# Two-layer attention block: layer 0's gate matrix rounded during attention and turned by a DMA; bf16 weight copies made DRAM to DRAM

**Profile.** One profiled execution on the slowest core, in us unless ns is written; L12 is line 12 of the kernel. 1 busy time (PEld: TensorE's weight loads), 2 busy tenths in 40 slices (PEclk: granted clock), 3 DMA queues, 4 the chain that ended last, 5 costly groups with the idle time before them and its releaser, 6 DMA issues. The chain is left out here.

```text
span 4486.8 us, 69276 instructions; the slowest of 8 cores (4427.5 to 4486.8 us)
## 1 busy us (share of the span) xinstructions
PE 3741.6 (83%) x21683; PEld 1639.7 (37%) x21946; DVE 2266.5 (51%) x3840; ACT 2128.1 (47%) x2400; POOL 636.0 (14%) x801
## 2 busy tenths in 40 slices
PE   3788679999899988089467866686999999999998
PEld 1344323333333333034232323232444444444443
DVE  4555356666666654266675637662333333333333
ACT  2566478888888887011354535453222222222222
POOL 1000111222112121000335313441000000000000
PEclk8899889999999999599796978688999999999999
DMA  9777646565656563647510122013422122222212
GB/s 215 241 218 229 215 154 197 167 206 175 191 163 195 158 188 96 172 146 229 150 62 26 52 93 81 25 47 91 141 73 64 55 71 64 66 60 64 73 43 61
DMA packets 421272, 562.61 MB, mean 125 GB/s; under 512 B 234264, under 2 KB 325400, under 8 KB 405656
## 3 DMA queue, kind: packets, MB, share of 16 engines
q1 hardware_dynamic: 389176, 431.27, 32.2%
q0 software_dynamic: 31744, 126.89, 9.9%
HBM read 359.96 MB, written 178.20 MB: 120 GB/s over the span
## 5 line engine op out<-in xcount | busy, mean ns | idle before, releaser
L881 ACT ACTIVATE b_ex<-b_sc 128x1024 bf16<-128x1024 f32 x1024 | 1008.2, 1023 | 187.9 <-PE b_sc L784 91.5
L807 PE MATMUL b_oo<-b_ex,b_v 128*128 128x512 bf16 (+8 forms) x2384 | 610.5, 347 | 36.6 <-issue 17.1
L2006 PE MATMUL g_pgu<-g_wg,g_xq 128*128 128x512 fp8e4 x2048 | 485.5, 380 | 20.7 <-DMA g_wu<-h_wu 20.1
L2074 DVE TENSOR_TENSOR g_gu<-g_pgu,g_sg 128x512 f32<-128x512 f32 x256 | 176.6, 690 | 625.3 <-PE g_pgu L2006 625.1
L2006 PE MATMUL g_pgu<-g_wu,g_xq 128*128 128x512 fp8e4 x2048 | 484.9, 380 | 0.7 <-DVE g_gu L2074 0.7
L2045 ACT ACTIVATE g_sg<-g_pgu,g_sga 128x512 f32<-128x512 f32 x256 | 175.7, 687 | 631.2 <-PE g_pgu L2006 629.7
L2019 PE MATMUL g_pd<-g_wd,g_hT 128*128 128x512 fp8e4 x2048 | 449.5, 380 | 5.1 <-DMA g_hT<-g_hq 5.1
L768 PE MATMUL b_sc<-b_q,b_k 64*128 64x512 bf16 (+3 forms) x2432 | 414.0, 358 | 38.1 <-DVE b_t L898 28.9
L624 POOL COPY b_strip<-b_ex 128x320 bf16<-128x320 bf16 (+2 forms) x352 | 190.7, 542 | 926.7 <-ACT b_ex L881 887.1
L2006 PEld LDWEIGHTS g_pgu<-g_wg,g_xq 128*128 128x128 bf16 x2048 | 200.5, 98 | 263.8 <-issue 23.3
L2019 PEld LDWEIGHTS g_pd<-g_wd,g_hT 128*128 128x128 bf16 x2048 | 200.8, 98 | 248.7 <-issue 8.6
(11 more groups left out here) (225 smaller groups left out, 5290.8 us busy)
## 6 DMA issues: line engine op xcount, KB each, us to landing
h_t<-b_rsb SPq DMA_DIRECT2D x32, 768.0 KB, 10.3
b_t<-h_t SPq DMA_DIRECT2D x32, 768.0 KB, 7.0
a_x<-x SPq DMA_DIRECT2D x32, 512.0 KB, 10.0
q_w<-wg POOLq DMA_DIRECT2D x16, 1024.0 KB, 7.9
h_qk<-a_qk SPq DMA_DIRECT2D x64, 256.0 KB, 5.7
h_v<-a_v SPq DMA_DIRECT2D x16, 1024.0 KB, 15.8
q_w<-wu POOLq DMA_DIRECT2D x16, 1024.0 KB, 7.3
q_w<-wd POOLq DMA_DIRECT2D x16, 1024.0 KB, 8.2
```

The lines of the kernel that those rows point to most:

```text
L807: ins = pe.matmul(o_[:, a:b], tab[:, ci * 192 + 64 * h:ci * 192 + 64 * h + 128], ex[u % NA][:, h * 512 + a:h * 512 + b], start=(v % 16 == ...
L881: a.activation(ex[u % NA][:], sc[u % 2][:], AT.Exp, scale=0.125).then_inc(ex_ok, 1)
L2006: ins = pe.matmul(pgu[bank][:], xqT[G % 2][:, k * 512 + r * 128:k * 512 + (r + 1) * 128], w_[:, k * INNER + c * 512:k * INNER + (c + 1) * ...
L2074: v.tensor_tensor(gu[:, c * 512:(c + 1) * 512], pgu[2 * (n % NB) + 1][:], sg[n % 3][:], ALU.mult).then_inc(gu_ok, 1)
```

**Starting point.**

| | us |
|---|---|
| time, median of 3 (range) | 4501.34 (4496.25 to 4632.18) |
| the profiled execution: time / span of its slowest core | 4488.28 / 4486.8 |
| spans of the 8 cores | 4427.5 to 4486.8 |
| PE busy / DVE busy / ACT busy / POOL busy | 3741.6 / 2266.5 / 2128.1 / 636.0 |
| ACT `b_ex` (attention's exponentials), busy | 1008.2 |
| HBM read / written, MB | 359.96 / 178.20 |

**Reference program.**

```python
x = hidden_states                                  # [16, 2048, 1024] fp32
# layer 0: softmax attention with relative positions, times a gate
xn = layernorm(x)
s = attention(xn, Wq, Wk, Wv, rel_k, rel_v) @ Wo.T + bo
rhs_scale = maximum(max(abs(rhs), axis=0), 1e-12) / 127        # rhs [1024, 1024]
q_rhs = clip(round(rhs / rhs_scale), -127, 127)
g = silu((q_lhs @ q_rhs) * lhs_scale * rhs_scale)  # q_lhs: xn rounded the same way, by rows
x = x + s * g
# layer 1: linear attention (features of degree 2), times a feed-forward gate
xn = layernorm(x)
s = linear_attention(xn @ Wq.T, xn @ Wk.T, xn @ Wv.T) @ Wo.T
g = silu(bitlinear(silu(bitlinear(xn, w_gate)) * bitlinear(xn, w_up), w_down))
out = x + s * g
```

**Change tried.** During attention the transposed matrix `rhst` is fetched in four chunks of two column blocks, in pairs 2, 5, 8 and 11; VectorE takes the maxima and rounds each chunk in units 60 to 62, and GpSimd's queue stores it to DRAM as bf16. In pair 12 GpSimd's queue gets four casting DRAM-to-DRAM transfers (`wo`, `wqk2`, `wv2`, `wo2`) and the store of the scales. The gate stage loads `wo`, turns `h_rq` with one DMA transpose on SP's queue and reads the scales; layer 1 loads its weights as bf16 on SP's queue, for both sequences.

```diff
+RPAIR = (2, 5, 8, 11)
+QITEM = []
+for _P in range(16):
+    QITEM += WITEM[3 * _P:3 * _P + 3]
+    if _P in RPAIR:
+        QITEM.append(("rhst", WCH * RPAIR.index(_P)))
...
@@ phase_attn @@
+        R_AT = {60: 0, 61: 1, 62: 2}
...
                 def keep(n):
-                    nm, o = WITEM[n]
-                    g.wait_ge(w8_ok, n + 1)
-                    g.dma_start(out=d[f"h_{nm}8"].ap()[:, o:o + WCH], in_=w8[n % 2][:]).then_inc(w8_st[n % 2], 16)
+                    nm, o = QITEM[n]
+                    if nm == "rhst":
+                        j = o // WCH
+                        g.wait_ge(rq_ok, j + 1)
+                        g.dma_start(out=AP(d["h_rq"].ap().tensor, 2 * j * 128 * D, [[D, 128], [128 * D, 2], [1, D]]),
+                                    in_=wc[:].rearrange("p (k c) -> p k c", c=D)).then_inc(rq_st, 16)
+                    else:
+                        g.wait_ge(w8_ok, w8s(n))
+                        g.dma_start(out=d[f"h_{nm}8"].ap()[:, o:o + WCH], in_=w8[n % 2][:]).then_inc(w8_st[n % 2], 16)
                     if n + 2 < NW:
                         fetch(n + 2)
...
                         if v in (8, 14, 36):
-                            keep(3 * P + (8, 14, 36).index(v))
+                            keep(first(P) + (8, 14, 36).index(v))
+                        if v == 63 and P in RPAIR:
+                            keep(first(P) + 3)
+                        if v == 20 and P == RPAIR[-1] + 1:
+                            for nm in ("wo", "wqk2", "wv2", "wo2"):
+                                g.dma_start(out=d["h_" + nm].ap(), in_=d[nm].ap()).then_inc(cw_st, 16)
+                            g.dma_start(out=AP(d["h_rs"].ap().tensor, 0, [[1, 128], [128, NK], [1, 1]]),
+                                        in_=AP(rcol, 0, [[NK, 128], [1, NK], [1, 1]]),
+                                        allow_slow_non_contiguous=True).then_inc(rc_st, 16)
...
+                def rounded(n, step):
+                    r = QITEM[n][1] // WCH
+                    if step == 0:
+                        v.wait_ge(wf_ld[n % 2], 16 * (n // 2 + 1))
+                        v.tensor_reduce(rcol[:, 2 * r:2 * r + 2], wf[n % 2][:].rearrange("p (k c) -> p k c", c=D), AX.X,
+                                        ALU.max, apply_absolute_value=True)
+                        v.drain()
+                        v.tensor_scalar(rcol[:, 2 * r:2 * r + 2], rcol[:, 2 * r:2 * r + 2], 1e-12, 1.0 / 127.0, ALU.max,
+                                        ALU.mult)
+                        v.drain()
+                        v.reciprocal(rinv[:, 2 * r:2 * r + 2], rcol[:, 2 * r:2 * r + 2])
+                    elif step == 1:
+                        v.drain()
+                        for k in range(2):
+                            v.tensor_scalar(wf[n % 2][:, k * D:(k + 1) * D], wf[n % 2][:, k * D:(k + 1) * D],
+                                            rinv[:, 2 * r + k:2 * r + k + 1], MAGIC, ALU.mult, ALU.add)
+                    else:
+                        v.drain()
+                        v.tensor_scalar(wc[:], wf[n % 2][:], MAGIC, None, ALU.subtract).then_inc(rq_ok, 1)
+                        v.drain()
...
                     if P < NP and k in W_AT:
-                        ternary(3 * P + W_AT[k][0], W_AT[k][1])
+                        ternary(first(P) + W_AT[k][0], W_AT[k][1])
+                    if P in RPAIR and k in R_AT:
+                        rounded(first(P) + 3, R_AT[k])
@@ phase_gate @@
-            def pool_prog(g):
-                for k in range(NK):
-                    g.dma_start(out=wo[:, k * D:(k + 1) * D], in_=d["wo"].ap()[:, k * D:(k + 1) * D]).then_inc(w_ld, 16)
-            blk.gpsimd(pool_prog)
...
-                s.dma_start(out=rst[:], in_=d["rhst"].ap()).then_inc(r_ld, 16)
-                s.dma_start(out=rsw[:], in_=d["rhsw"].ap()).then_inc(b_ld, 16)
+                s.dma_start(out=wo[:], in_=d["h_wo"].ap()).then_inc(w_ld, 16)
+                group(0)
                 s.dma_start(out=bo[:], in_=AP(d["bo"].ap().tensor, 0, [[0, 128], [1, D]])).then_inc(b_ld, 16)
-                group(0)
-                group(1)
+                s.dma_start_transpose(out=rq[:].rearrange("p (k c) -> p k c", c=D), in_=d["h_rq"].ap()).then_inc(r_q, 16)
+                s.dma_start(out=rmul[:], in_=AP(d["h_rs"].ap().tensor, 0, [[0, 128], [1, D]])).then_inc(r_bc, 16)
                 for g in range(3):
                     tile(g)
-                s.wait_ge(r_max, 1)
-                s.dma_start(out=AP(d["h_rs"].ap().tensor, 0, [[1, 128], [128, NK], [1, 1]]),
-                            in_=AP(rcol, 0, [[NK, 128], [1, NK], [1, 1]]), allow_slow_non_contiguous=True).then_inc(r_wr, 16)
-                s.wait_ge(r_wr, 16)
-                s.dma_start(out=rmul[:], in_=AP(d["h_rs"].ap().tensor, 0, [[0, 128], [1, D]])).then_inc(r_bc, 16)
+                group(1)
...
-                v.wait_ge(r_ld, 16)
-                v.tensor_reduce(rcol[:], rst[:].rearrange("p (k c) -> p k c", c=D), AX.X, ALU.max,
-                                apply_absolute_value=True)
-                v.drain()
-                v.tensor_scalar(rcol[:], rcol[:], 1e-12, 1.0 / 127.0, ALU.max, ALU.mult).then_inc(r_max, 1)
+                v.wait_ge(b_ld, 16)
                 v.wait_ge(r_bc, 16)
-                v.reciprocal(rinv[:], rmul[:])
-                v.wait_ge(b_ld, 32)
-                v.drain()
-                for k in range(NK):
-                    v.tensor_tensor(sb[k % 2][:], rsw[:, k * D:(k + 1) * D], rinv[:], ALU.mult)
-                    v.drain()
-                    ins = v.tensor_scalar(rq[:, k * D:(k + 1) * D], sb[k % 2][:], MAGIC, MAGIC, ALU.add, ALU.subtract)
-                ins.then_inc(r_q, 1)
-                v.drain()
@@ lin_project (layer 1) @@
-                    for k in range(NK):
-                        g_.dma_start(out=wqk[:, k * 512:(k + 1) * 512],
-                                     in_=d["wqk2"].ap()[:, k * 512:(k + 1) * 512]).then_inc(w_ld, 16)
-                        g_.dma_start(out=wv[:, k * D:(k + 1) * D], in_=d["wv2"].ap()[:, k * D:(k + 1) * D]).then_inc(w_ld, 16)
-                    for k in range(NK):
-                        g_.dma_start(out=wo[:, k * D:(k + 1) * D], in_=d["wo2"].ap()[:, k * D:(k + 1) * D]).then_inc(wo_ld, 16)
...
-                    if sq == 1 and tl == 1:
-                        s.dma_start(out=wqk[:], in_=d["h_wqk"].ap()).then_inc(w_back, 16)
-                        s.dma_start(out=wv[:], in_=d["h_wv"].ap()).then_inc(w_back, 16)
+                    if tl == 1:
+                        s.dma_start(out=wqk[:], in_=d["h_wqk2"].ap()).then_inc(w_ld, 16)
+                        s.dma_start(out=wv[:], in_=d["h_wv2"].ap()).then_inc(w_ld, 16)
                     if sq == 0 and tl == 8:
-                        s.wait_ge(w_ld, 32 * NK)
-                        s.dma_start(out=d["h_wqk"].ap(), in_=wqk[:]).then_inc(w_st, 16)
-                        s.dma_start(out=d["h_wv"].ap(), in_=wv[:]).then_inc(w_st, 16)
+                        s.dma_start(out=wo[:], in_=d["h_wo2"].ap()).then_inc(wo_ld, 16)
```

More of the change, by code:

```diff
@@ L74, in declare @@
     ein("x", [NSEQ, T, D])
-    for n in ("wq", "wk", "wv", "wo", "rhsw", "rhst", "wv2", "wo2"):
+    for n in ("wq", "wk", "wv", "wo", "rhst", "wv2", "wo2"):
         ein(n, [128, NK * D])
@@ L109, in declare @@
     buf("h_rs", [1, D], F32)
-    buf("h_wqk", [128, NK * 512])
-    buf("h_wv", [128, NK * D])
+    buf("h_wqk2", [128, NK * 512])
+    buf("h_wo", [128, NK * D])
+    buf("h_wv2", [128, NK * D])
+    buf("h_wo2", [128, NK * D])
+    buf("h_rq", [D, D])
     buf("h_wg8", [128, NK * INNER], F8)
@@ L568, in phase_attn @@
         rpb = rp[:].bitcast(BF16)
-        NW = len(WITEM)
+        NW = len(QITEM)
+        first = lambda P: 3 * P + sum(p < P for p in RPAIR)
+        w8s = lambda n: sum(QITEM[m][0] != "rhst" for m in range(n + 1))
+        w8p = lambda n: sum(QITEM[m][0] != "rhst" for m in range(n % 2, n + 1, 2))
+        rcol = pr.sbuf(ps, "b_rcol", [128, NK], F32)
+        rinv = pr.sbuf(ps, "b_rinv", [128, NK], F32)
+        rq_ok, rq_st, rc_st, cw_st = pr.sem("b_rq_ok"), pr.sem("b_rq_st"), pr.sem("b_rc_st"), pr.sem("b_cw_st")
         wf = [pr.sbuf(ps, f"b_wf{i}", [128, WCH], F32) for i in range(2)]
@@ L627, in pool_prog @@
                 for i in range(2):
-                    g.wait_ge(w8_st[i], 16 * NW // 2)
+                    g.wait_ge(w8_st[i], 16 * w8p(NW - 2 + i))
+                g.wait_ge(rq_st, 16 * len(RPAIR))
+                g.wait_ge(rc_st, 16)
+                g.wait_ge(cw_st, 16 * 4)
             blk.gpsimd(pool_prog)
@@ L954, in evac @@
                     v.tensor_copy(eb[P % 2][:, cols], oo[(2 * tile + 1) % 3][:]).then_inc(ev_ok, 1)
+                def rounded(n, step):
[18 more added lines that the diff above has]
+                        v.drain()
                 def ternary(n, step):
-                    j = n // (NW // 3)
+                    j = ("wg", "wu", "wd").index(QITEM[n][0])
```

(25 more changed lines are left out.)

**Forecast.** The prediction took waits at two stage starts, and PE inside attention, to set the time. Its sum was 4501 - 66 (gate) - 14 (layer 1) + 8 (rounding) + 9 (copies) = 4438 us, range 4402 to 4482.

**Effect.** Slower: a run takes 0.69% more time than it did.

The changed kernel takes 4521.98 us (median of 14 runs, lowest 4489.90); the kernel before, on the same chips, 4495.26 (median of 14, lowest 4465.82). The ratio is 1.0069, interval 1.0038 to 1.0099: slower by 0.7%, some 31 us, where 63 us less had been forecast. The medians are over all executions, the ratios only over those in which neither die had a lower clock than the other, and the profiles are of such executions too, except those of the copies in shorter rows and of the rounding left out, where the clock of one die was lower only behind the stretches that are compared here.

A forecast was written before the change was run, and what follows sets the result against it.

The forecast's parts named there:

- some 90 us of crowding, in which table and strip loads come late: 9 us: Attention: four copies reading 14 MB and writing 7, with DMA already 55% busy, delay table and strip loads; 9 us added.
- 66 us less: Gate stage's start: loads, casting and scale chain leave the start; gate product near 1856 instead of 1922.7 us.
- 14 us less: Layer 1's start: bf16 weights over SP's queue remove most of the projections' 19.4 us wait for cast weights.
- 8 us: Attention: four roundings add 22 us of VectorE work, mostly hidden, but delayed mask products cost 8 us.
- mask products queue behind it: Attention: mask products wait behind VectorE's rounding, some 5.5 us each, 22 in all; 8 us added.
- The strongest way to the slower side: Gate and attention: transpose some 90 us, copies hold GpSimd's queue, ScalarE stops 60 us; about 4560 us; over 2% slower: 0.03.

**Why the prediction was wrong: the copies' crowding was priced at 9 us and cost over 60.**

**The main cause.** Four casting DRAM-to-DRAM copies, 14 MB read and 7 MB written, were queued at once in the thirteenth of the sixteen pairs of attention's heads. They kept the DMA engines all but full for some 65 us. On every core the 16 KB store of the inverse sums took 59 to 76 us to land, SP's queue, which issues in order, held all later loads, and PE stood still for 53 to 71 us. The interval between two pairs' output stores, 75.0 us before, was 155.4. With the copies cut into 28 transfers spread over fourteen pairs it was 95.1, and the ratio to the kernel before went from 1.0069 (1.0038 to 1.0099) to 0.9943 (0.9914 to 0.9972), everything else kept.

**The failed step** was "some 90 us of crowding, in which table and strip loads come late: 9 us". The length, some 65 us measured, was on the safe side. The price was wrong: no row gave the 9 us, and it took late loads for a small loss beside work that goes on. But SP's queue holds a chain in each pair: the loads of the inverses and of the shifted strips go out when the store of the sums has landed, the load of the tables when the store of the tables has. Two queues took turns packet by packet on the DMA engines (124 packets to 124 in 20 us), and a packet of the copies had 29 KB, one of the 16 KB store 64 bytes, and each of its 256 packets had to wait for its turn. PE, which works in order, came to a product that waits for this chain and stood still with it, and what was lost is nearly the burst's own length: of the 155.4 us, 75.0 are the interval of before and some 7 the rounding's, by the other roundings; of the 73 left the scattered store of the scales, issued behind the copies, took 11 (144.0 us with it moved to the next pair), so that the copies cost about 62. With the same copies in rows of 8 KB the 16 KB store landed after 17 to 24 us, but the wait for the tables behind it grew to 18 to 40 us, and only 15 us of the interval came back. With the burst 12 units later the table load took the whole stall, 60 to 71 us.

**The gate stage: the gain was right, its path in part.** "66 us less" was 72.2 (from SP's first load of the stage to the first gate product 96.8 and then 24.6 us, mean of the cores). The prediction ran 18 us of loads and 18 us of transpose one after the other, 38 us from the first load to the first gate product; on core 7, 25.2 were measured. The transpose, issued 8.8 us after the first load, ran beside the loads, so the projection started after 14.9 us and the gate product only 10.3 later. The transpose itself took 16.3 us for the 18 estimated. The Trainium skill, DMA: Bandwidth & Descriptors, section "Latency and other measured facts", has 261 GB/s for a DMA transpose; by an estimate from it the 2 MB take 8 us. Here 2 MB in 16.3 us, beside a load of 0.5 MB and the tail of the others, are 129 GB/s, and the measurement decides. Ahead of it the load of the bias held SP's queue for 6.9 us, and PE waited 4.5 us for the transpose; the bias load behind it was not tried.

**Layer 1's start: right.** "14 us less" was 11.8 (from the first load to the first projection 39.2 and then 27.4 us).

**The rounding: the size was off.** "8 us" for four roundings was some 20 to 27: three of them made their intervals 6.3, 6.5 and 7.2 us longer, and the fourth lies in the burst's interval, where it can't be told apart. With copies spread, leaving VectorE's part out brought 5.0 of 9.6 us back in each of those three, and nothing (95.1 to 94.8) in the fourth. So part was VectorE, as argued ("mask products queue behind it"), together with a wait of some 1 to 3 us for the chunk's store that the sum didn't have; the rest remained with only the transfers in place, and wasn't in the sum either.

**The strongest way to the slower side** had two halves, a slow transpose and copies that hold GpSimd's queue so that ScalarE stands still for 60 us. Neither happened as told: the transpose was not slow, and GpSimd's queue was not held (each copy took 0.51 us to issue, and GpSimd's wait of 59.8 us was for ScalarE). What was held was SP's queue, through the DMA engines that both share. That the stall had about the rival's 60 us is luck.

**The sum.** Gains of 84.0 us (80 forecast), losses of 100.4 us in attention (17 forecast); with 5.6 us ahead of the first output store, which other profiles scatter by as well, that is +22 in the mean span. The ratio of 1.0069 stands for +31 on the slowest core.

**What to carry to other kernels.**

The bulk transfer here took turns with the small ones packet by packet, and its packets of 29 KB were hundreds of times longer than those of the store that held everything. Before queuing megabytes beside latency-bound work, list the small transfers that wait for each other in that stretch, and price the burst at its full length unless the chain has that much slack. Cut it into pieces a few microseconds long (256 KB written landed after a median of 6.2 us here, 3.6 to 13.7) and spread them; short rows in one burst helped the single store but not the chain. Average DMA load, 55% here, says nothing of this.

**What the runs showed of the hardware.**

- One DMA transpose of 1024 x 1024 bf16 from DRAM to SBUF held SP's queue for 14.2 us and landed after 16.3.
- Two queues with work shared the DMA engines by packets, not by bytes: in 20 us 124 against 124 packets, but 3.54 against 0.01 MB; with shorter rows 406 against 405.
- A store of 4 KB in 1024 elements of 4 bytes, issued by GpSimd in the middle of a pair's chain, cost its interval 11 us in two comparisons, of which some 4 and 8 came back behind it. In the second it landed after 4.8 to 6.8 us itself, but SP then waited 10.8 to 12.8 us for the 16 KB store on seven of the eight cores, against 2.3 to 3.3 without it.
- During the stall the granted TensorE clock fell from 1.00 to 0.50, the 1.2 GHz level, after PE had gone idle, and was still 0.50 in the 10 us in which PE resumed.
